# A two-layer decoder: expert weights in 4 KB runs, slot weights on TensorE, 128-row pieces in both expert stages, and token weights loaded earlier

**Profile.** One profiled execution on the slowest core, in us unless ns is written; L12 is line 12 of the kernel. 1 busy time (PEld: TensorE's weight loads), 2 busy tenths in 40 slices (PEclk: granted clock), 3 DMA queues, 4 the chain that ended last, 5 costly groups with the idle time before them and its releaser, 6 DMA issues. The chain is left out here.

```text
span 2645.2 us, 44817 instructions
## 1 busy us (share of the span) xinstructions
PE 2332.6 (88%) x16148; PEld 1249.3 (47%) x16158; DVE 1566.0 (59%) x2541; ACT 1132.4 (43%) x2060; POOL 1063.1 (40%) x889
## 2 busy tenths in 40 slices
PE   6789988767897997999999999877789999959998
PEld 5533335246795772333333333643622222248887
DVE  5778874664342335666666664356789999562222
ACT  3536665440012332444444444234537777712221
POOL 3521103523441115776767777244620000016665
PEclk8889999788998998999999999988979999969999
DMA  5422213549994562222222221453521211065665
GB/s 149 138 72 67 67 33 88 113 124 291 350 315 147 192 224 79 86 70 89 82 67 85 89 69 54 141 129 86 169 63 37 63 34 38 14 163 162 197 198 139
DMA packets 232366, 315.53 MB, mean 119 GB/s; under 512 B 56069, under 2 KB 173087, under 8 KB 231678
## 3 DMA queue, kind: packets, MB, share of 16 engines
q1 hardware_dynamic: 188940, 236.99, 28.9%
q0 software_dynamic: 37536, 71.11, 11.2%
q10 hardware_dynamic: 5714, 5.11, 0.7%
HBM read 215.59 MB, written 96.83 MB: 118 GB/s over the span
## 5 line engine op out<-in xcount | busy, mean ns | idle before, releaser
L1758 ACT ACTIVATE a_probs<-a_cols 128x512 f32<-128x512 f32 (+3 forms) x896 | 445.3, 549 | 238.5 <-PE a_cols L1694 157.9
L1772 DVE TENSOR_REDUCE a_mxw<-a_rows 128x2 f32<-128x1024 f32 (+1 forms) x448 | 475.6, 1099 | 61.5 <-PE a_rows L1652 38.5
L2225 DVE TENSOR_REDUCE a_mxw<-a_rows 128x2 f32<-128x1024 f32 x248 | 303.6, 1224 | 200.6 <-PE a_rows L2036 197.9
L2204 ACT ACTIVATE a_probs<-a_cols 128x1024 f32<-128x1024 f32 x256 | 261.9, 1025 | 257.0 <-PE a_cols L2081 240.0
L2017 POOL TENSOR_TENSOR a_sums<-a_sums,a_probs 128x1024 f32<-128x1024 f32 x128 | 309.5, 2418 | 101.5 <-ACT a_probs L2204 88.8
L2529 PE MATMUL e_psU<-e_xT,e_w 128*128 128x128 f32 (+1 forms) x1472 | 252.5, 331 | 12.6 <-issue 8.7
L2529 PEld LDWEIGHTS e_psU<-e_xT,e_w 128*128 128x128 f32 x1472 | 229.2, 194 | 33.4 <-issue 12.4
L2017 POOL TENSOR_TENSOR a_sums<-a_probs 128x1024 f32<-128x1024 f32 x64 | 150.4, 2350 | 83.5 <-ACT a_probs L2204 83.5
L1694 PE MATMUL a_cols<-a_qs,a_ks 50*128 50x512 bf16 (+7 forms) x1120 | 171.6, 359 | 4.4 <-ACT a_probs L1758 4.3
L2543 PE MATMUL e_psD<-e_w,e_h 128*128 128x256 f32 x736 | 173.7, 379 | 0.0
L1616 POOL DMA_DIRECT2D attn_scratch<-a_on x40 | 19.2, 487 | 354.9 <-DVE a_on L1810 354.9
(11 more groups left out here) (330 smaller groups left out, 3773.2 us busy)
## 6 DMA issues: line engine op xcount, KB each, us to landing
e_w<-in_w SPq DMA_DIRECT2D x46, 1024.0 KB
e_w<-in_w SPq DMA_DIRECT2D x69, 512.0 KB
qk_wide_scratch<-t_f SPq DMA_DIRECT2D x32, 512.0 KB
a_qs<-q_scratch SPq DMA_DIRECT2D x168, 64.0 KB, 2.3
vw_scratch<-t_v SPq DMA_DIRECT2D x8, 1040.0 KB, 4.7
g_first_rows<-attn_scratch SPq DMA_DIRECT2D x32, 256.0 KB, 3.2
qk_wide_bf_scratch<-t_fb POOLq DMA_DIRECT2D x32, 256.0 KB, 3.0
g_first_rows<-attn_wide_scratch SPq DMA_DIRECT2D x8, 1024.0 KB, 5.4
```

Of the source, the lines that this page charges most:

```text
L1758: act.activation(pr[ug % RING][:, 2 * hp + e, c0:512], psC[(2 * at + e) % 3][:, 0:512 - c0], ACT.Exp, scale=scale).then_inc(ex_done, 1)
L1772: dve.tensor_reduce(mxw[w][:, a, hp, :, t % 4:t % 4 + 1], src[:, :, 0:n], AX.X, ALU.max).then_inc(s_free, 1)
L2204: act.activation(pr[i][:], psC[i % 2][:], ACT.Exp, scale=scale).then_inc(ex_done, 1)
L2225: dve.tensor_reduce(mxw[:, j % 2, :, j // 2:j // 2 + 1], src[:], AX.X, ALU.max).then_inc(s_free, 1)
```

**Old kernel.**

| what | value |
|---|---|
| median of three runs | 2648.03 us |
| the profiled execution, and its span | 2646.97 us, 2645.2 us |
| TensorE matmul busy | 2332.6 us (88%) |
| VectorE, ScalarE, GpSimd busy | 1566.0, 1132.4, 1063.1 us |
| DMA moved | 315.53 MB, mean 119 GB/s |
| layer 0 experts, first to last product | about 613 to 803 us |
| layer 1 experts, first to last product | about 2387 to 2637 us |

**Reference program.**

```python
# layer 0: one expert per row, F = 1024
assign = argmax(x @ centroids.T)
xn = layernorm(x) * ln_g[e] + ln_b[e]
y  = x + relu(xn @ w1[e].T + b1[e]) @ w2[e].T + b2[e]
a  = sigmoid(x @ centroids.T)[assign]
out = a * y + (1 - a) * x
# layer 1: two experts per row, F = 512
rw, sel = top_k(xf @ gate_w.T, 2); rw = softmax(rw)
for e in range(8):
    we = sum(where(sel == e, rw, 0), -1)
    out += (silu(xf @ w1[e].T) * (xf @ w3[e].T)) @ w2[e].T * we[:, None]
```

**Change tried.** Four things change. The experts' weights are laid out on the host so that each partition's weights are one run, loaded in runs of 1024 floats (4 KB) as several DMAs, and both stages have three weight buffers. Layer 1's pieces become 128 rows: 39 of them, with four row buffers. The slot weights, split into three bf16 parts, are put in slot order by products on TensorE instead of the table and the gathers. The token stage's weights are loaded in eight DMAs, spread over the head groups of layer 0's context attention.

```diff
+    def in_pieces(self, kbytes):
+        pieces = []
+        for dst, src in self.loads:
+            n = dst.shape[-1]
+            parts = max(1, int(np.prod(dst.shape)) * 4 // (kbytes * 1024))
+            for a in range(0, n, n // parts):
+                at = (slice(None),) * (len(dst.shape) - 1) + (slice(a, a + n // parts),)
+                pieces.append((dst[at], src[at], self.loaded))
+        self.n = 16 * len(pieces)
+        return pieces
...
@@ cross_attention_stage, SyncE
                     place(g)
                     if g + 2 < NG:
                         fetch(g + 2)
+                    for dst, src, sem in pieces_ahead[g - 1:g] if g < NG - 1 else pieces_ahead[g - 1:]:
+                        sp.dma_start(dst, src).then_inc(sem, 16)
...
-PIECE = {1: P, 2: 2 * P}
+PIECE = {1: P, 2: P}
...
-    WB = 3 if K == 1 else 2
+    WB = 3
+    XB = 2 * K
+    RUN = 1024
...
@@ moe_stage, SyncE
-                    pairs = [(w1s[i], w1)] + ([(w3s[i], w3)] if w3 is not None else []) + [(w2s[i], w2)]
-                    for dst, src in pairs:
-                        sp.dma_start(dst[:], src[bass.ds(e, 1), :, :].rearrange("e (k p) n -> p (e k) n", p=P)
+                    for at in range(0, w.shape[2], RUN):
+                        sp.dma_start(ws[i][:, at:at + RUN], w[bass.ds(e, 1), :, at:at + RUN].rearrange("e p x -> p (e x)")
                                      ).then_inc(ld[i], 16)
...
-                    if prefetch and isinstance(j, int) and j == NJ // 2:
-                        prefetch.load(sp)
...
@@ moe_stage, GpSimd
-                gather(0)
-                gather(1)
-                pool.wait_ge(slot_weights_ready, 1)
-                pool.wait_ge(table_stored, 16)
-                gather_weights(0)
-                gather_weights(1)
+                for j in range(XB):
+                    gather(j)
+                pool.wait_ge(onto_ready, 1)
                 for j in range(NJ):
-                    if j + 2 < NJ:
-                        gather(j + 2)
+                    if j + XB < NJ:
+                        gather(j + XB)
                     scatter(j)
-                    if j + 2 < NJ:
-                        gather_weights(j + 2)
...
@@ moe_stage, TensorE, between the up and the down products of a piece
+                        if j == 0:
+                            pe.wait_ge(by_weight_ready, 3)
+                            for s in range(KN):
+                                mm = pe.matmul(psW[:, 0:3 * NB], in_slot[:, s, :], by_weight[:, s].rearrange("p a n -> p (a n)"),
+                                               start=s == 0, stop=s == KN - 1)
+                            mm.then_inc(weights_inverted, 1)
...
@@ moe_stage, VectorE, before the pieces
+                for n in range(3):
+                    op(dve.tensor_copy(weight_parts[:, n, :], left))
+                    if n < 2:
+                        op(dve.tensor_tensor(weight_left[:], left, weight_parts[:, n, :], ALU.subtract))
+                        left = weight_left[:]
+                for n in range(3):
+                    dve.tensor_tensor(by_weight[:, :, n, :], in_block[:],
+                                      weight_parts[:, n, :].unsqueeze(2).broadcast_to([P, KN, NB]), ALU.mult
+                                      ).then_inc(by_weight_ready, 1)
...
@@ moe_stage, VectorE, per piece
-                    dve.wait_ge(w_ld[p], 16 * RT * (r + 1))
...
-                        dve.tensor_scalar(yo[p][:, t, :], rows_of_t, of_slot[p][:, t:t + 1], None, ALU.mult).then_inc(y_ready, 1)
+                        n = j * RT + t
+                        dve.tensor_scalar(yo[p][:, t, :], rows_of_t, of_slot[:, n:n + 1], None, ALU.mult).then_inc(y_ready, 1)
```

More of the change, by code:

```diff
@@ L322, in setup_stage @@
                          "tiles": ([[P, 2 * NT]], P, 0), "starts1": ([[PIECE[1], n_pieces(1)]], 0, 0), "starts2": ([[PIECE[2], n_pieces(2)]], 0, 0),
-                         "spare": ([[T, 2], [0, NB[1] // 2], [P, 2]], T + P, 1)}
+                         "spare": ([[T, 2], [0, (NB[1] + 1) // 2], [P, 2]], T + P, 1)}
         ints = {name: st.sb(f"{name}_i", list(G[name].shape), I32) for name in whole_numbers}
@@ L1076, in context_loads, with cross_attention_stage @@
     return loads
-def cross_attention_stage(nc, G, tag, *, layer, q, o, masked, n_loads, bias, prefetch, first, rows_ahead, scores_from):
+def cross_attention_stage(nc, G, tag, *, layer, q, o, masked, n_loads, bias, prefetch, first, rows_ahead, scores_from,
+                          pieces_ahead=()):
     H, hd = 4, 16
@@ L2314, in n_pieces, with moe_stage @@
     return n
-def moe_stage(nc, G, tag, K, rows, sums, table_of_weights, *, F, w1, w2, w3=None, b1=None, b2=None, g=None, b=None, reload=None,
+def moe_stage(nc, G, tag, K, rows, sums, *, F, w, scales=None, b2=None, reload=None,
               prefetch=None):
@@ L2326, in moe_stage @@
     RT = R // P
-    UP = NF * (2 if w3 is not None else 1)
-    affine = g is not None
+    affine = scales is not None
+    gated_by_second = not affine
+    UP = NF * (2 if gated_by_second else 1)
     def in_pieces(eng, step):
@@ L2361, in moe_stage @@
         onto, beyond = st.sb("onto", [P, NB], I32), st.sb("beyond", [P, NB], I32)
[L2362 to L2366, removed]
+        of_slot = st.sb("of_slot", [P, NB])
+        weight_left = st.sb("weight_left", [P, KN])
+        weight_parts = st.sb("weight_parts", [P, 3, KN], BF16)
+        by_weight = (G["first_q"][:].rearrange("p k m w t -> p (k m w t)")[:, 0:KN * 3 * NB]
+                     .rearrange("p (s a n) -> p s a n", a=3, n=NB))
+        onto_ready = st.sem("onto_ready")
+        by_weight_ready, weights_inverted = st.sem("by_weight_ready"), st.sem("weights_inverted")
         y_added = st.sem("y_added")
@@ L2373, in moe_stage @@
         inverted, indices_ready = st.sem("inverted"), st.sem("indices_ready")
-        xg = [st.sb(f"xg{p}", [P, RT, D]) for p in range(2)]
+        xg = [st.sb(f"xg{p}", [P, RT, D]) for p in range(XB)]
         xT = [st.sb(f"xT{p}", [P, KD, R]) for p in range(2)]
-        w1s = [st.sb(f"w1_{i}", [P, KD, F]) for i in range(WB)]
-        w3s = [st.sb(f"w3_{i}", [P, KD, F]) for i in range(WB)] if w3 is not None else None
-        w2s = [st.sb(f"w2_{i}", [P, NF, D]) for i in range(WB)]
+        ws = [st.sb(f"w{i}", [P, w.shape[2]]) for i in range(WB)]
+        ups = [[t[:, KD * F * n:KD * F * (n + 1)].rearrange("p (k f) -> p k f", f=F) for n in range(UP // NF)] for t in ws]
+        downs = [t[:, KD * F * (UP // NF):].rearrange("p (m d) -> p m d", d=D) for t in ws]
         if affine:
-            gb = [st.sb(f"gb{i}", [P, 2, KD]) for i in range(WB)]
-            b1s = [st.sb(f"b1_{i}", [P, NF]) for i in range(WB)]
+            small = [st.sb(f"small{i}", [P, 2 * KD + NF]) for i in range(WB)]
+            gb = [t[:, 0:2 * KD].rearrange("p (n k) -> p n k", k=KD) for t in small]
+            b1s = [t[:, 2 * KD:] for t in small]
             b2s = [st.sb(f"b2_{i}", [P, RT, D]) for i in range(WB)]
@@ L2390, in moe_stage @@
         psD = [st.ps(f"psD{t}", [P, D]) for t in range(RT)]
+        psW = st.ps("psW", [P, 512])
         ld = [st.sem(f"loaded{i}") for i in range(WB)]
         gb_ld = [st.sem(f"scales_loaded{i}") for i in range(WB)]
-        x_ld = [st.sem(f"rows_loaded{p}") for p in range(2)]
+        x_ld = [st.sem(f"rows_loaded{p}") for p in range(XB)]
         turned, xT_ready = st.sem("turned"), st.sem("xT_ready")
@@ L2397, in moe_stage @@
         stored = [st.sem(f"stored{p}") for p in range(2)]
-        n_ld = 16 * (3 + RT if affine else 3)
+        n_ld = 16 * (w.shape[2] // RUN + (RT if affine else 0))
         uses = [(NJ + 1) // 2, NJ // 2]
@@ L2412, in step @@
                     if affine:
-                        for n, src in enumerate((g, b)):
-                            sp.dma_start(gb[i][:, n, :], src[bass.ds(e, 1), :, :].rearrange("e p k -> p (e k)")
-                                         ).then_inc(gb_ld[i], 16)
-                    pairs = [(w1s[i], w1)] + ([(w3s[i], w3)] if w3 is not None else []) + [(w2s[i], w2)]
-                    for dst, src in pairs:
-                        sp.dma_start(dst[:], src[bass.ds(e, 1), :, :].rearrange("e (k p) n -> p (e k) n", p=P)
+                        sp.dma_start(small[i][:], scales[bass.ds(e, 1), :, :].rearrange("e p k -> p (e k)")
+                                     ).then_inc(gb_ld[i], 16)
+                    for at in range(0, w.shape[2], RUN):
+                        sp.dma_start(ws[i][:, at:at + RUN], w[bass.ds(e, 1), :, at:at + RUN].rearrange("e p x -> p (e x)")
                                      ).then_inc(ld[i], 16)
                     if affine:
-                        sp.dma_start(b1s[i][:], b1[bass.ds(e, 1), :, :].rearrange("e p k -> p (e k)")
-                                     ).then_inc(ld[i], 16)
                         wait(sp, y_ready, RT * (j - WB + 1))
@@ L2442, in gather @@
                 def gather(j):
-                    p = j % 2
```

(68 more changed lines are left out.)

**Estimate beforehand.** It took TensorE to bound layer 0's experts, and a chain of 39 scatters, each awaiting the last one's landing, layer 1's. Gains of 10 + 8 - 2 = 16 us gave 2632 us, range 2606 to 2660.

**Outcome.** The kernel now needs 0.61% less time.

The kernel after took 2632.12 us (median of 20 runs, 2618.21 to 2649.27) beside 2648.36 us for the kernel before on the same chip: the ratio is 0.9939, 95% interval 0.9922 to 0.9956, so 16 us faster. The profiled execution has a span of 2631.9 us. One note on the diff above: the line that loads at the middle piece is shown there as removed; it stays in the code and is only handed no weights any more.

The account below looks back on a forecast made before the run.

Parts of the forecast that it names:

- 10 us less in layer 0: Layer 0's experts, 690 to 720 us: moving the token stage's 3 MB of weights into the context attention takes back about 10 us.
- 8 us less in layer 1: Layer 1's experts: 39 scatter links of 6.0 to 6.2 us, 234 to 242 us against 246 us; 8 us taken off.
- 2 us more: A 2 us cost subtracted from the gains in the sum 10 + 8 - 2, without saying which cost it is.
- 1 or 2 us lost in the context attention: Layer 0's context attention, where the token stage's weights are now loaded, may lose 1 or 2 us.
- 2 us of new work that a shorter end gives back: Layer 1: VectorE's slot-weight work before the first piece costs some 2 us; one last scatter instead of two returns it.
- TensorE's 30 us: Layer 1's experts: 39 pieces of 5.5 us make 216 us, 30 us less than 246, if TensorE stays the limit; doubted.
- longer runs: Weight runs of 4 KB should ease layer 0's DMA and, with missing weight gathers, may bring layer 1's link to 6.0 to 6.2 us.
- The predicted other outcome: Layer 1's links as long as layer 0's: 39 x 7.1 = 277 us, 31 us more, ending at 2669 us; slower: 0.19.

**Why the prediction was right in its sum and wrong in part of its terms.**

The prediction said 2632 us as a sum: 10 us less in layer 0, 8 us less in layer 1, 2 us more. It does not name the 2 us. It speaks of 1 or 2 us lost in the context attention, and of 2 us of new work that a shorter end gives back. The sum was met to 0.1 us (2632.12 us), and that is luck: layer 0 gave what was said, layer 1 almost nothing, and some 4 us came from code that the change did not touch.

**Main cause: the 3 MB of token weights left layer 0's experts.** With that load alone put back the kernel took 2644.32 us, so the move is worth 12.2 of the 16 us, give or take some 6 by the intervals of the two ratios. That run also loads four whole tensors where the change has eight parts, so place and size of the loads were not told apart. The stretch from the context attention to the token stage behind the experts takes 337.4, 332.4 and 336.5 us in the three kernels that load these weights early (the kernel after, the same with layer 1's chain of scatters cut in two, the same with the old short weight runs). It takes 344.9, 344.4 and 348.0 us in the three that load them at the middle piece (the kernel before, the kernel after with the load put back, the kernel before with small pieces alone): 10.3 us between the means. In the kernel before TensorE worked 20.33 of the 30 us from 690 to 720, after the change 29.40 us. The predicted 10 us came from that window and were right in place and about right in size. The predicted loss of 1 or 2 us in the context attention is not shown: that stage takes 85.4 to 90.0 us in the three kernels with the loads in it and 85.3 to 88.4 us in the three without.

**A term that failed: the 8 us less in layer 1.** The mechanism was right. The term took 8 us off layer 1's experts. The prediction doubted that TensorE's 30 us could be had, since scatters would now chain 39 times, and set a link, from one scatter's issue to the next, at 6.0 to 6.2 us; it is 6.17 us. That the wait of each scatter for its neighbour is the limit was shown by adding the odd pieces to another tensor, so that the chain is two: 2606.03 us, with TensorE busy 40.00 of 40 us, and 24.5 us less in layer 1's experts (285.3 to 260.8). What was mis-sized is the stage around the chain. The prediction set 39 links against 23 x 10.7 = 246 us of TensorE work and called the difference the gain. In fact the chain begins 10.6 us after the first product (2377.3 to 2387.9) and the kernel ends 9.6 us after the last scatter was issued (2622.3 to 2631.9): 10.6 + 38 x 6.17 + 9.6 = 254.6 us, against 256.7 us from the first product to the end before. So 20.2 us stand around the chain, where 10.7 us stood around the 246 us of products. That is 2 us less, not 8, and in two more kernels with the new stage and its single chain, the one with the load put back and the one with short runs, it is 256.6 and 256.5 us: no gain.

**The end was expected to be shorter, and is longer.** One last scatter instead of two was to give back 2 us. The last product ended 8.4 us ahead of the end before and 11.9 us after. When the last scatter had landed, the end of the stage stood 4.3 us more, 1.5 us before. It waited for a DRAIN of GpSimd, the instruction with which it closes the stage: 8.26 us long, from just ahead of the last scatter to 2630.3, with TensorE's queue done at 2620.0. The DRAIN takes 8.25 or 8.26 us in the three kernels that were made from the kernel after too, 6.34 us in the kernel before, and 4.27 us (0.4 us past the landing) in the kernel before with small pieces alone. What makes it longer is not shown; with the 1.5 us of before, layer 1 would have saved 2.8 us more.

**The new work: about the size that was said, in another place.** The prediction set VectorE's new work for the slot weights at some 2 us ahead of the first piece. VectorE spends 5.7 us on it (2372.0 to 2377.7), 4.20 us of them in three multiplications, but it is done before TensorE asks for it. What lengthens the way to the first scatter is the slot weights' product on TensorE between the first up and down products, 1.89 us. In two kernels whose first up product takes the same 4.03 us, the first scatter goes out 9.1 us after that product's start with the new work (the kernel after with the old short runs) and 7.4 us with the old gathers (the kernel before with small pieces alone): 1.7 us.

**A reason that failed: longer runs.** The prediction credited 4 KB runs with easing layer 0's DMA and shortening a link. With the old short runs the kernel took 2633.73 us and a link 6.26 us, a difference of 0.09 us a link or 3.4 us in 38, within the spread of these runs. The missing weight gathers and the additional row buffers did more: with the small pieces alone in the kernel before, a link was 6.48 us and TensorE waited 30.3 us for rows, and that kernel took 2652.18 us, no better than 2648.25 us. From the first product to the end its layer 1 took 259.4 us, some 3 us more than the 256.5 us with short runs.

So the sum was met with about 10 to 12 us from layer 0's load, where 10 less 1 or 2 were expected, and 0 to 2 us from layer 1, where 8 were. The rest shows in layer 1 ahead of its experts, in equal code: 1542.7 and 1540.3 us in the two kernels with the old expert stages, 1537.2 to 1539.2 us in the four with the new ones. No run shows why, and the prediction had no term for it.

The predicted other outcome, links of 7.1 us as in layer 0, did not come. The DMA share in layer 1 is 0.90 to 0.96 and not above 1, and a scatter there lands in 5.9 us.

The Trainium skill, "DMA: Bandwidth & Descriptors", section "Rules for kernel authors", says that an accumulating DMA reads its destination and writes it later, that another accumulate's write to the same bytes landing in between is lost, and that one has to wait for the earlier DMA's semaphore. The kernel does so; what this wait costs the traces show, 130.2 us of GpSimd's time in layer 1, and that it ends as soon as neighbours add to different tensors. That an update is lost was not tried here.

**What to carry to other kernels.**

When an engine's work is cut, look for the next chain that has a cost for each piece and count its links: smaller pieces saved TensorE 30 us of work here and made a serial chain of 39 links instead of 23, and the two cancelled but for 0 to 2 us. Size a serial chain from its first link to the end of the kernel, with what precedes it and its last landing, not as links alone. Bulk loads for a later stage belong where DMA engines idle (a share of 0.37 to 0.54 in the context attention before), not in the one stage that fills them (1.06), whatever its arithmetic leaves idle. And when a view names an engine for a wait, see whether that engine was done: the end of this kernel was put down to TensorE, which had finished 10 us earlier.

**What the runs showed that was not expected.**

- The time to land grew while the kernel got faster: 8.0 us with two scatters under way, 5.9 us with one. The time of one DMA says little without knowing who waits for it.
- With 201,292 packets instead of 158,668 for the same 262.16 MB, the queue's share stayed at 31.0%. The Trainium skill, "DMA: Bandwidth & Descriptors", section "Why small descriptors are slow (HBM only)", puts some 3 cycles of overhead on each packet, 27% for a descriptor of 256 bytes. By the same count the 42,624 packets more would add some 1.5% to the queue's work, 0.5 points of the 31.0% (an estimate from that page). No run here shows it: the share was 30.8 and 30.2% in two other kernels with the same bytes in long runs, so it moves by more than that from kernel to kernel.
- GpSimd's DRAIN at the end of the last stage, 8.26 us where the kernel before has 6.34 us, stays open in its length; no run isolated what it waits for.
- In layer 1's experts with the chain cut, 330 to 337 GB/s at a share of 1.01 to 1.02 kept TensorE full; a full DMA was no limit by itself.
